# Layer 0's query factors made block by block inside the score loop of a four-layer graph attention kernel

## The chip, the cores and the metric

One core of one Trainium2 chip runs the kernel. The time is that of the device, in microseconds (us), for one execution. TensorE multiplies matrices, VectorE and ScalarE compute elementwise (ScalarE also functions), GpSimd computes elementwise from SBUF, and SyncE issues the DMAs of this kernel, all in one queue that is spread over 16 DMA engines.

## The reference, cut to what matters

`x` is 6144x128, `adj` a 6144x6144 matrix of 0 and 1 (int32). Four layers follow one another, each `x = x + attention(relu(layernorm(x)))` over all 6144 rows. The change touches layer 0 only:

```python
h = jnp.maximum(_layernorm(x, axis=-1), 0.0)
anchor_adj = jnp.einsum('md,de,ne->mn', h, weight, input)
scores = jnp.where(adj > 0, anchor_adj, NEG_PAD)
atten = jax.nn.softmax(scores / TEMPERATURE, axis=1)
x = x + atten @ input
```

`input` is here both the keys and the values. Layers 1 to 3 have scores that are a sum of one number of the row and one of the column, under a leaky relu, with the same mask.

## The kernel before, in words

**Layer 0** works on 16 blocks of 384 queries (`BLOCKS_A`, `WA`). Scores are held transposed, 128 keys on the partitions and 384 queries along the row; two key tiles make a pair, 24 pairs (`PAIRS`) a block, 384 steps (`STEPS_A`) in all. A step is one pair n = 24 b + t:

- TensorE, `gen` (lines 388 to 403): the score product, for each of the two key tiles `key_hi` x `g_hi`, `key_hi` x `g_lo`, `key_lo` x `g_hi` (L400, L401, L402) into a PSUM pair, two pairs deep. `g` = the query factor, `weight^T relu(layernorm(x))^T` of the block, split in a high half (rounded to the short fp32 format) and a low half, the rest. Keys are split the same way.
- VectorE, `evac` (L804): adds the mask and writes the pair into one of 28 slots of `arena` (`HELD`); `keep_max` (L815) keeps the running maximum over the keys.
- When a block's 24 pairs are through, the maximum goes over the partitions: VectorE L820, TensorE L411 (`row_max_t`), VectorE L824, TensorE L419 (`row_max_b`), ScalarE L616 (`spread_max`, into `max_all`).
- GpSimd then subtracts it from each held pair (L337), ScalarE takes the exp (L626, `exps`), and TensorE multiplies with the values (`av`, L428). These run 27 steps (`LAG`) behind `gen` on TensorE and 26 on ScalarE. VectorE's `take` (L837, L841) divides and adds to `x` for block b - 2 at t = 3.
- ScalarE, `edges` (L609): turns an adjacency load of four key tiles (two steps) into bytes. It is done two loads ahead (`CONV_LEAD`), in ScalarE's loop ahead of that step's `spread_max` and exp. SyncE loads adjacency into three buffers (`load_adj`, L244) and stores the byte mask for the later layers (`store_mask`, L248), every third load.

Each engine's order is written out by hand: one Python loop over n for each engine, and semaphores between them. An engine executes its own stream strictly in order.

**Ahead of this loop** all query factors are made. SyncE issues four weight loads, three broadcast loads of the attention vectors, `x` in four parts, all keys (3 MB), three adjacency loads. Then for groups of 768 queries, from the last to the first: `moments` on VectorE (L733, L737, L740), the square root on ScalarE (L546), reciprocal and shift on VectorE (L772, L774), normalising on ScalarE (L593), transposes on TensorE (L351), relu on ScalarE (L552), the product with `weight` on TensorE (`g_rows`, L374), high half on ScalarE (L582), low half on VectorE (L757). 14 of the 16 factors are stored to DRAM (`g_scr`, L257) and loaded again one block ahead during the loop (`load_g`, L251). VectorE splits all keys in two instructions (`split_keys`, L720 and L723). The values are loaded last (L259), in one DMA whose pieces are 512 bytes, as `U0` has a 129th column.

**Layers 1 to 3** (L487, L924) follow. `turn` numbers their transposed groups, and those of layer 0 with them.

Of the kernel before, what the change touches and what calls it, by code (L numbers as in the profile page):

```python
# [50 lines left out]
CONSTS = 3  # L51
X_LOADS = 4
STAGED = 8
# [27 lines left out]
def program(nc, x_in, adj_in_d, inp_nat, inp_t, w_in, a_in, mask_scr, g_scr, out_d):  # L81
    ctx = ExitStack()
    with ctx:
# [29 lines left out]
        Wraw = stagef[:, ADJ:ADJ + 4 * D].rearrange("p (l f) -> p l f", l=4)  # L113
        a_rows = stagef[:, ADJ + 4 * D:ADJ + 4 * D + LAYERS * 2 * D].rearrange("p (l f) -> p l f", l=LAYERS)
        w_dot = stagef[:, ADJ + (4 + LAYERS * 2) * D:ADJ + (5 + LAYERS * 2) * D]
# [4 lines left out]
        part_max = h_blk[:, 0:WA]  # L120
        max_c = sb("max_c", [P, SUB_A], F32)
# [8 lines left out]
        shift = sb("shift", [P, SLOTS, SUB_G], F32)  # L130
# [23 lines left out]

        def av_bank(b):
            return 6 + b % 2 if b < BLOCKS_A - 1 else 0
# [4 lines left out]
        def max_of(b):  # L161
            return max_all[:, :] if b < BLOCKS_A - 1 else last_max[:, 1, :]


        x_in_s = [sem(f"x_in{i}") for i in range(X_LOADS)]
        key_in, val_in, w_in_s, consts = (sem(n) for n in ("key_in", "val_in", "w_in", "consts"))
        dve_pro, key_split, wx_ready = sem("dve_pro"), sem("key_split"), sem("wx_ready")
        stat_ready, aggr_ready, var_ready, std_ready, shift_ready, rc_ready, h_ready, tr_ready, hT_ready = (
            sem(n) for n in ("stat_ready", "aggr_ready", "var_ready", "std_ready", "shift_ready", "rc_ready", "h_ready",
                             "tr_ready", "hT_ready"))  # L170
        g_ready, g_half, g_made, g_in = sem("g_ready"), sem("g_half"), sem("g_made"), sem("g_in")
        g_staged = sem("g_staged")
        g_stored = [sem(f"g_stored{i}") for i in range(2)]
# [34 lines left out]
        def g_slot(b):  # L208


            if b >= STAGED:
                return key_lo[:, (b - STAGED) * 2 * WA:(b - STAGED + 1) * 2 * WA]
            return G[:, (b % 2) * 2 * WA:(b % 2 + 1) * 2 * WA]

        def turn(k, q):

            return k * BLOCKS_G + (q if k else BLOCKS_G - 1 - q)
# [13 lines left out]
        def _(sp):  # L231
            for i in range(4):
                sp.dma_start(Wraw[:, i, :], w_in[i]).then_inc(w_in_s, 16)
            for i in range(LAYERS):
                sp.dma_start(a_rows[:, i, :], a_in[i].to_broadcast([P, 2 * D])).then_inc(w_in_s, 16)
            for i in range(X_LOADS):
                rows = slice(TILES - (i + 1) * TILES // X_LOADS, TILES - i * TILES // X_LOADS)
                sp.dma_start(X[:, rows, :], x_in[:, rows, :]).then_inc(x_in_s[i], 16)
            sp.dma_start(third[2], inp_t).then_inc(key_in, 16)
# [10 lines left out]
            def load_g(b):  # L250
                sp.dma_start(G[:, (b % 2) * 2 * WA:(b % 2 + 1) * 2 * WA].bitcast(F32), g_scr[b]).then_inc(g_in, 16)  # L251

            for m in range(3):
                load_adj(m)
            for b in range(BLOCKS_A - 1, 1, -1):
                sp.wait_ge(g_made, BLOCKS_A - b)
                sp.dma_start(g_scr[b], g_slot(b).bitcast(F32)  # L257
                             ).then_inc(g_staged if b >= STAGED else g_stored[b % 2], 16)
            sp.dma_start(U0[:, :, 0:D], inp_nat).then_inc(val_in, 16)  # L259
            sp.wait_ge(g_staged, 16 * (BLOCKS_A - STAGED))  # L260
            for s in g_stored:
                sp.wait_ge(s, 16 * (STAGED // 2 - 1))
            sp.wait_ge(g_made, BLOCKS_A)
            sp.sem_inc(g_in, 2 * 16)
# [60 lines left out]
        def _(pool):  # L325
# [4 lines left out]
            pool.memset(one_row[:, :], 1.0).then_inc(consts, 1)  # L330

            for n in range(STEPS_A):
# [9 lines left out]
        def _(pe):  # L342
# [12 lines left out]
            def project(l, q, hT, banks=4):  # L355

                for i in range(2):
                    pe.wait_ge(hT_ready, 2 * ((l + 1) * BLOCKS_G + q) + i + 1)
# [8 lines left out]
            def g_rows(q):  # L367

                for b in (2 * q + 1, 2 * q):
                    i = BLOCKS_A - 1 - b  # L370
                    pe.wait_ge(hT_ready, 2 * turn(0, q) + 2)
                    if i >= 2:
                        pe.wait_ge(g_made, i - 1)
                    pe.matmul(bank(2 + b % 2, WA), Wraw[:, 0, :], third[1][:, b * WA:(b + 1) * WA],  # L374
                              start=True, stop=True).then_inc(g_ready, 1)
# [12 lines left out]
            def gen(n):  # L388

                b, t = n // PAIRS, n % PAIRS  # L390
                if t == 0:
                    pe.wait_ge(g_in, 16 * (b + 1))
# [708 lines left out]
```

## Time and profile before

| what | value |
|---|---|
| runs shown | 2739.78, 2743.40, 2741.07 us; median 2741.07 |
| profiled execution | 2740.76 us, its span 2739.0 us |
| TensorE busy | 2617.4 us of the span (96%) |
| VectorE, ScalarE, GpSimd busy | 2189.9, 757.3, 666.8 us |
| layer 0's loop | first score product at 62.27 us, first value product at 117.66 us |

All times are microseconds from the start of the span. PE is TensorE, DVE VectorE, ACT ScalarE, POOL GpSimd, SPq SyncE's queue. "arena<-ps" tells what an instruction writes and reads. An engine's busy time is worth something only where another waits for it: TensorE is at 96%, so the profile has to say which of the remaining stretches has TensorE waiting, and for whom.

### The profile page before, as it was taken

The page shows a single profiled execution, that of the slowest core. Times are in us where ns is not written, and L with a number is a line of the kernel's source. Part 1 is how long each engine was busy: PE and PEld are TensorE (multiplying, and loading weights), DVE is VectorE, ACT ScalarE, POOL GpSimd, SP SyncE. Part 2 cuts the span into 40 slices and gives each one's busy share as a digit, 9 for nine tenths or more (in the row PEclk, how much of TensorE's full clock was granted, in tenths as well). Part 3 has the DMA queues.
Part 4 walks back from the last instruction along what each step waited for, and adds up shares of the span by engine and source line. Part 5 has one row for each costly group of instructions (what it writes and reads, how often), then busy time and mean ns, then how long its engine had stood idle before and what let it go on. Part 6 is the DMA issues. An engine that isn't in the chain of part 4 may idle for free.

```text
span 2739.0 us, 53181 instructions
## 1 busy us (share of the span) xinstructions
PE 2617.4 (96%) x21506; PEld 2575.7 (94%) x21506; DVE 2189.9 (80%) x3080; ACT 757.3 (28%) x987; POOL 666.8 (24%) x379
## 2 busy tenths in 40 slices
PE   4799999999999998999999979999999989999998
PEld 2699999999999997999999969999999879999998
DVE  6988888888888876888888858888888778887887
ACT  5565556665556653000000010111010110000000
POOL 0377667777667760000000000000000000000000
PEclk8999999999999999999999989999999989999999
DMA  6866766666666610222222212222222212222222
GB/s 251 300 222 202 219 197 199 218 219 202 220 196 198 211 63 19 70 71 72 69 71 69 72 50 70 70 70 70 70 70 70 70 53 70 70 71 77 80 70 81
DMA packets 69659, 329.72 MB, mean 120 GB/s; under 512 B 6320, under 2 KB 7216, under 8 KB 68784
## 3 DMA queue, kind: packets, MB, share of 16 engines
q1 hardware_dynamic: 69424, 326.26, 36.4%
q8 instruction: 187, 3.06, 0.5%
q14 instruction: 48, 0.39, 0.0%
HBM read 279.84 MB, written 46.40 MB: 119 GB/s over the span
## 4 chain that ended last, share of the span: by engine, by line
PE 91%; DVE 4%; issue 2%; POOL 2%; ACT 1%; DMA 1%; DVEq 0%; SPq 0%; POOLq 0%; ACTq 0%
PE ps L487 57%; PE ps L428 18%; PE ps L401 4%; PE ps L400 4%; PE ps L402 4%; POOL arena L337 2%; PE ps L361 1%; PE ps L364 1%; DVE arena L804 1%; PE ps L351 1%; DMA stage<-adj_dram 0%; DVE stats L733 0%; PE ps L419 0%; ACT arena L593 0%; DVE arena L924 0%
## 5 line engine op out<-in xcount | busy, mean ns | idle before, releaser
L924 DVE SCALAR_TENSOR_TENSOR arena<-arena,T,key_hi 128x768 f32<-128x768 uint8 (+1 forms) x1152 | 1144.0, 1016 | 271.7 <-PE ps L487 266.9
L487 PEld LDWEIGHTS ps<-U,arena 128*128 128x128 f32 x9216 | 1035.5, 192 | 21.3 <-issue 11.8
L487 PE MATMUL ps<-U,arena 128*128 128x129 f32 x9216 | 1037.5, 276 | 18.1 <-DVE arena L924 18.1
L337 POOL TENSOR_TENSOR arena<-arena,max_all 128x768 f32<-128x768 f32 x360 | 644.5, 1842 | 332.7 <-ACT max_all L616 332.7
L428 PE MATMUL ps<-U,arena 128*128 128x129 f32 x4608 | 572.8, 275 | 2.0 <-ACT arena L626 2.0
L428 PEld LDWEIGHTS ps<-U,arena 128*128 128x128 f32 x4608 | 563.9, 191 | 2.5 <-issue 1.7
L487 PEld LDWEIGHTS ps<-stage,arena 128*128 128x128 f32 x4608 | 518.6, 192 | 14.7 <-issue 8.6
L487 PE MATMUL ps<-stage,arena 128*128 128x129 f32 x4608 | 519.8, 276 | 12.2 <-DVE arena L924 12.2
L804 DVE SCALAR_TENSOR_TENSOR arena<-stage,ps 128x768 f32<-128x768 uint8 x384 | 365.9, 953 | 153.2 <-PE ps L402 152.0
L815 DVE TENSOR_TENSOR ps<-ps,arena 128x768 f32<-128x768 f32 x352 | 340.2, 966 | 12.1
L609 ACT ACTIVATE stage<-stage 128x1536 uint8<-128x1536 int32 x192 | 282.5, 1472 | 218.8 <-DVE arena L804 191.7
L626 ACT ACTIVATE arena<-arena 128x768 f32<-128x768 f32 x384 | 311.1, 834 | 99.3 <-POOL arena L337 99.2
L400 PE MATMUL ps<-G,key_hi 128*128 128x384 f32 x768 | 294.2, 383 | 12.8 <-DVE arena L804 10.7
L401 PE MATMUL ps<-G,key_hi 128*128 128x384 f32 x768 | 262.2, 341 | 0.0
L402 PE MATMUL ps<-G,key_lo 128*128 128x384 f32 x768 | 260.8, 340 | 0.0
L400 PEld LDWEIGHTS ps<-G,key_hi 128*128 128x128 f32 x768 | 146.8, 191 | 20.5 <-DVE arena L804 16.3
L649 ACT ACTIVATE arena<-arena (+1 forms) x24 | 20.2, 844 | 511.7 <-DVE arena L902 511.6
L401 PEld LDWEIGHTS ps<-G,key_hi 128*128 128x128 f32 x768 | 146.9, 191 | 0.0
L402 PEld LDWEIGHTS ps<-G,key_lo 128*128 128x128 f32 x768 | 145.2, 189 | 0.0
L546 ACT ACTIVATE rstd<-var 128x6 f32<-128x6 f32 x32 | 6.5, 206 | 391.2 <-DVE var L740 391.2
L552 ACT ACTIVATE arena<-ps 128x384 f32<-128x384 f32 x64 | 30.7, 486 | 215.9 <-PE ps L351 215.8
L654 ACT ACTIVATE arena<-arena 128x768 f32<-128x768 f32 x8 | 6.8, 844 | 236.4 <-DVE arena L961 236.4
(102 smaller groups left out, 794.8 us busy)
## 6 DMA issues: line engine op xcount, KB each, us to landing
stage<-adj_dram SPq DMA_DIRECT2D x192, 768.0 KB, 5.0
key_hi<-mask_scr SPq DMA_DIRECT2D x96, 1152.0 KB, 5.8
mask_scr<-stage SPq DMA_DIRECT2D x64, 576.0 KB, 6.4
G<-g_scr SPq DMA_DIRECT2D x14, 384.0 KB, 3.2
X<-x_dram SPq DMA_DIRECT2D x4, 768.0 KB, 9.1
arena<-keys_dram SPq DMA_DIRECT2D x1, 3072.0 KB, 17.5
g_scr<-key_lo SPq DMA_DIRECT2D x8, 384.0 KB, 2.8
U<-values_dram SPq DMA_DIRECT2D x1, 3072.0 KB, 15.3
```

Source lines behind the costliest of these rows:

```text
L337: pool.tensor_tensor(held(n), held(n), max_of(b).unsqueeze(1).to_broadcast([P, 2, WA]), ALU.subtract).then_inc(sub_done, 1)
L400: pe.matmul(o, key_hi[:, c], g_hi, start=True, stop=False)
L401: pe.matmul(o, key_hi[:, c], g_lo, start=False, stop=False)
L402: mm = pe.matmul(o, key_lo[:, c], g_hi, start=False, stop=True)
L428: mm = pe.matmul(bank(av_bank(b), 512)[:, c * E:(c + 1) * E], held(n)[:, q, c * P:(c + 1) * P], U0[:, 2 * t + q, :], start=(t == 0 and q = ...
L487: mm = pe.matmul(bank(2 * s + c // 3, 512)[:, (c % 3) * E:(c % 3 + 1) * E], pring[:, j % RING, c * P:(c + 1) * P], U_of[l][:, j, :], start ...
L552: act.activation(hT[:, i * WA:(i + 1) * WA], bank(4 + i, WA), ACT.Relu, accum_out=hs_part[:, ds(2 * q + i, 1)]).then_inc(hT_ready, 1)
L609: act.activation(edge[:, c % 2, (m % 3) * GROUP * WA:(m % 3 + 1) * GROUP * WA], adjb[:, m % 3, :], ACT.Sign).then_inc(edge_made, 1)
L626: act.activation(held(n), held(n), ACT.Exp, scale=1.0 / (TEMPERATURE * UNIT)).then_inc(exp_done, 1)
L804: dve.scalar_tensor_tensor(out=held(n), in0=edge[:, c % 2, k * 2 * WA:(k + 1) * 2 * WA].rearrange("p (q w) -> p q w", q=2), scalar=1.0, in ...
L815: dve.tensor_tensor(run_max if t < PAIRS - 1 else last_max, run_max, held(n), ALU.max).then_inc(max_done, 1)
L924: dve.scalar_tensor_tensor(out=pring[:, j % RING, :].rearrange(two, h=2), in0=R[:, ds(q * WG, WG)].rearrange(two, h=2), scalar=T[:, j:j + ...
```

## The change

The factors are no longer made ahead of the loop. Factor 0 is made at the start; factor b + 1 during block b, one set of instructions on each engine, put into the loops at fixed steps (`G_STEPS`). `g_scr`, its stores and loads and the storage in `key_lo` are gone.

- VectorE: `g_moments(b + 1)` after pair 4 of block b, `g_shifts` after pair 9, `g_low` after pair 18.
- GpSimd: the inverse square root, as a power and one Newton step (`roots_g`), for factor b + 2 ahead of its subtraction of pair 3 of block b; for factor 1 between its key chunks. Factor 0 takes ScalarE's square root as before.
- ScalarE: `g_normal` at step 10, `g_relus` at 12, `g_high` at 16.
- TensorE: `g_turn` after `gen` of step 11, `g_rows` after `gen` of step 14.
- Keys come in eight chunks of six tiles, into the last eight slots of `arena`; ScalarE rounds a chunk to `key_hi`, GpSimd subtracts to get `key_lo`.
- Loads are issued in another order, and the values in four parts. The weights of layers 1 to 3 lie in `U0` until the values come.

```diff
+KEY_CHUNK = 6
+KEY_CHUNKS = TILES // KEY_CHUNK
+VAL_LOADS = 4
+G_STEPS = 4, 11, 14, 16, 18
...
@@ block.sync
+            load_x(0, 0, SUB_A)
+            sp.dma_start(w0[:, :], w_in[0]).then_inc(w0_in, 16)
+            load_keys(0)
+            load_adj(0)
+            for i in range(LAYERS):
+                sp.dma_start(Wraw[:, i, :], w_in[1 + i]).then_inc(w_in_s, 16)
+                sp.dma_start(a_rows[:, i, :], a_in[i].to_broadcast([P, 2 * D])).then_inc(w_in_s, 16)
+            load_keys(1)
+            load_adj(1)
+            load_x(1, SUB_A, 2 * SUB_A)
+            load_keys(2)
+            load_adj(2)
+            load_keys(3)
             for m in range(BLOCKS_A * GROUPS):
                 b, g = m // GROUPS, m % GROUPS
                 if m >= 3:
                     load_adj(m)
+                if 3 <= m < 7:
+                    load_keys(m + 1)
+                if 7 <= m < 7 + VAL_LOADS:
+                    load_values(m - 7)
+                if m == 11:
+                    load_x(2, 2 * SUB_A, TILES)
                 if m >= 5 and (m - 5) % 3 == 0:
                     store_mask((m - 5) // 3)
-                if g == 5 and 0 < b < BLOCKS_A - 1:
-                    sp.wait_ge(scores_ready, b * PAIRS + 1)
-                    load_g(b + 1)
...
@@ block.gpsimd
+            def roots_g(b):
+
+                v, y, z = var[:, 0, 0:SUB_A], rstd_g[:, :], z_g[:, :]
+                pool.wait_ge(g_var, b + 1)
+                own = Tally(g_pow, (b - 1) * 4)
+                own.inc(pool.tensor_tensor(y, v, neg_half[:, :], ALU.pow))
+                own.wait(pool)
+                own.inc(pool.tensor_tensor(z, y, y, ALU.mult))
+                own.wait(pool)
+                own.inc(pool.tensor_tensor(z, z, v, ALU.mult))
+                own.wait(pool)
+                own.inc(pool.tensor_scalar(z, z, -0.5, 1.5, ALU.mult, ALU.add))
+                own.wait(pool)
+                pool.tensor_tensor(y, y, z, ALU.mult).then_inc(g_rstd, 1)
+
+            for k in range(KEY_CHUNKS):
+                cols = slice(k * KEY_CHUNK * P, (k + 1) * KEY_CHUNK * P)
+                pool.wait_ge(key_high, k + 1)
+                pool.tensor_tensor(key_lo[:, cols], raw_keys(k), key_hi[:, cols].bitcast(F32),
+                                   ALU.subtract).then_inc(key_split, 1)
+                if k == 3:
+                    roots_g(1)
 
             for n in range(STEPS_A):
                 b, t = n // PAIRS, n % PAIRS
                 if t == 0:
                     pool.wait_ge(max_spread, b + 1)
+                if t == 3 and b + 2 < BLOCKS_A:
+                    roots_g(b + 2)
                 if b < BLOCKS_A - 1 or t % 2 == 0:
                     pool.tensor_tensor(held(n), held(n), max_of(b).unsqueeze(1).to_broadcast([P, 2, WA]),
                                        ALU.subtract).then_inc(sub_done, 1)
...
@@ block.tensor
+            def g_turn(b):
+
+                pe.wait_ge(g_norm, b + 1)
+                for c in range(SUB_A):
+                    mm = pe.transpose(bank(g_bank(b), WA)[:, c * P:(c + 1) * P], h_g[:, c * P:(c + 1) * P],
+                                      identF[:, :])
+                mm.then_inc(g_tr, 1)
+
+            def g_rows(b):
+
+                pe.wait_ge(g_relu, b + 1)
+                pe.matmul(bank(g_bank(b), WA), w0[:, :], hT_g, start=True, stop=True).then_inc(g_ready, 1)
...
             for n in range(STEPS_A + LAG):
+                b, t = n // PAIRS, n % PAIRS
                 if n < STEPS_A:
                     gen(n)
+                if b < BLOCKS_A - 1 and t == G_STEPS[1]:
+                    g_turn(b + 1)
+                if b < BLOCKS_A - 1 and t == G_STEPS[2]:
+                    g_rows(b + 1)
...
@@ block.scalar
+            def g_normal(b):
+
+                act.wait_ge(g_shift, b + 1)
+                for c in range(SUB_A):
+                    mm = act.activation(h_g[:, c * D:(c + 1) * D], X[:, b * SUB_A + c, :], ACT.Identity,
+                                        scale=rstd_g[:, c:c + 1], bias=shift[:, c:c + 1])
+                mm.then_inc(g_norm, 1)
...
             for n in range(STEPS_A + LAG):
+                b, t = n // PAIRS, n % PAIRS
                 m = n // 2 + CONV_LEAD
                 if n % 2 == 0 and m < BLOCKS_A * GROUPS:
                     edges(m)
+                if b == 0 and 2 * t % KEY_CHUNK == 0 and 2 * t // KEY_CHUNK + 2 < KEY_CHUNKS:
+                    keys_high(2 * t // KEY_CHUNK + 2)
+                if b < BLOCKS_A - 1 and t == G_STEPS[0] + 6:
+                    g_normal(b + 1)
+                if b < BLOCKS_A - 1 and t == G_STEPS[1] + 1:
+                    g_relus(b + 1)
+                if b < BLOCKS_A - 1 and t == G_STEPS[3]:
+                    g_high(b + 1)
                 if n % PAIRS == 2 and PAIRS <= n < STEPS_A + PAIRS:
                     spread_max(n // PAIRS - 1)
                 if 0 <= n - LAG + 1 < STEPS_A:
                     exps(n - LAG + 1)
...
@@ block.vector
+            def g_moments(b):
+
+                for c in range(SUB_A):
+                    mm = dve.bn_stats(stats[:, c, :], X[:, b * SUB_A + c, :])
+                mm.then_inc(g_stat, 1)
+                dve.wait_ge(g_stat, b + 1)
+                for c in range(SUB_A):
+                    mm = dve.bn_aggr(mv[:, 0, c, :], stats[:, c, :])
+                mm.then_inc(g_aggr, 1)
+                dve.wait_ge(g_aggr, b + 1)
+                dve.tensor_scalar(var[:, 0, 0:SUB_A], mv[:, 0, 0:SUB_A, 1], EPS, None, ALU.add).then_inc(g_var, 1)
...
+            g_low(0)
             for n in range(STEPS_A):
                 b, t = n // PAIRS, n % PAIRS
                 evac(n)
                 keep_max(n)
+                if b < BLOCKS_A - 1 and t == G_STEPS[0]:
+                    dve.wait_ge(x_in_s[1 if b == 0 else 2], 16)
+                    g_moments(b + 1)
+                if b < BLOCKS_A - 1 and t == G_STEPS[0] + 5:
+                    g_shifts(b + 1)
+                if b < BLOCKS_A - 1 and t == G_STEPS[4]:
+                    g_low(b + 1)
                 if t == 0 and b >= 1:
                     row_max_c(b - 1)
                 if t == PAIRS - 1:
                     row_max_p(b)
                 if t == LAG - PAIRS and b >= 2:
                     take(b - 2)
```

## Rows read from the trace of the kernel before

**Rows 1.** The page: the chain that ended last, by engine.

```profile
PE 91%; DVE 4%; issue 2%; POOL 2%; ACT 1%; DMA 1%; DVEq 0%; SPq 0%; POOLq 0%; ACTq 0%
```

**Rows 2.** Windows: busy us of PE, PEld, DVE, ACT, POOL; granted clock, DMA share, GB/s.

```profile
0.00:8.00 8.00, 0.00 (x0) 0.00 (x0) 0.00 (x0) 1.28 (x1) 0.84 (x7) 1.00 0.37 103
10.00:28.00 18.00, 7.09 (x24) 5.12 (x25) 13.64 (x90) 11.54 (x36) 0.00 (x0) 1.00 1.01 424
...
58.90:71.50 12.60, 10.00 (x35) 8.24 (x34) 7.91 (x10) 5.09 (x5) 0.00 (x0) 0.64 1.01 291
...
89.09:107.19 18.10, 13.04 (x60) 9.84 (x60) 17.79 (x20) 8.91 (x7) 0.00 (x0) 1.00 0.96 331
...
150.00:944.00 794.00, 794.00 (x5965) 792.12 (x5964) 647.05 (x733) 479.49 (x498) 574.45 (x322) 1.00 0.65 207
```

**Rows 3.** Timeline of the start: start us, us, engine, line, instruction [idle before, releaser].

```profile
9.27 0.23 DVE L707 COPY WX<-stage 128x128 f32<-128x128 f32 x1 [9.27 <-DMA stage<-a_dram]
...
16.30 2.42 ACT L593 ACTIVATE arena<-X,shift,rstd 128x128 f32<-128x128 f32 x6
...
62.27 0.66 PE L400 MATMUL ps<-G,key_hi 128*128 128x384 f32 x1 [2.07 <-SPq L264]
...
110.47 1.49 ACT L609 ACTIVATE stage<-stage 128x1536 uint8<-128x1536 int32 x1 [1.80 <-DMA stage<-adj_dram]
...
114.23 0.49 ACT L616 ACTIVATE max_all<-ps 128x384 f32<-128x384 f32 x1 [2.27 <-PE ps L419]
...
114.73 1.28 ACT L626 ACT_TABLE_LOAD   x1
114.80 12.53 POOL L337 TENSOR_TENSOR arena<-arena,max_all 128x768 f32<-128x768 f32 x7 [113.18 <-ACT max_all L616]
...
117.66 1.58 PE L428 MATMUL ps<-U,arena 128*128 128x129 f32 x12 [1.37 <-ACT arena L626]
```

**Rows 4.** Chain near 933 us (three transposes), then timeline of the prologue's factor products.

```profile
933.18 0.33 PE ps L411 x3
...
37.70 1.53 PE L374 MATMUL ps<-arena,stage 128*128 128x384 f32 x4
```

**Rows 5.** Timeline at the first block boundary, then at the one near 230 us.

```profile
121.33 0.97 DVE L815 TENSOR_TENSOR ps<-ps,arena 128x768 f32<-128x768 f32 x1
...
124.95 1.50 PE L428 MATMUL ps<-U,arena 128*128 128x129 f32 x12
...
231.12 19.72 POOL L337 TENSOR_TENSOR arena<-arena,max_all 128x768 f32<-128x768 f32 x11 [15.72 <-ACT max_all L616]
...
238.22 0.94 DVE L804 SCALAR_TENSOR_TENSOR arena<-stage,ps 128x768 f32<-128x768 uint8 x1
239.20 0.97 DVE L815 TENSOR_TENSOR ps<-ps,arena 128x768 f32<-128x768 f32 x1
...
242.39 1.50 PE L428 MATMUL ps<-U,arena 128*128 128x129 f32 x12
```

**Rows 6.** Timeline of the prologue: one set of moments of six tiles on VectorE.

```profile
13.86 1.25 DVE L733 BATCH_NORM_STATS2 stats<-X 128x6 f32<-128x128 f32 x6
...
15.26 0.51 DVE L737 BATCH_NORM_AGGREGATE mv<-stats 128x2 f32<-128x6 f32 x6
15.80 0.17 DVE L740 TENSOR_SCALAR var<-mv 128x6 f32<-128x6 f32 x1
```

**Rows 7.** Timeline of the prologue: GpSimd's small operations.

```profile
0.31 0.11 POOL L1091 MEMSET const-bfloat16-1.0<- 128x1 bf16 x1
...
0.75 0.20 POOL L326 MEMSET identF<- 128x128 f32 x1 [0.29 <-POOLq L1091]
...
1.19 0.29 POOL L328 TENSOR_SCALAR_AFFINE_SELECT identF<-identF 128x128 f32<-128x128 f32 x1 [0.24 <-POOL identF L326]
```

**Rows 8.** Timeline, then window, of TensorE after an idle stretch (columns as in rows 2).

```profile
77.84 0.44 PE L400 MATMUL ps<-G,key_hi 128*128 128x384 f32 x1 [1.61 <-DVE arena L804]
...
77.00:83.00 6.00, 5.15 (x18) 4.28 (x18) 5.90 (x7) 2.97 (x2) 0.00 (x0) 0.72 0.99 364
```

More of the change, by code:

```diff
@@ L129, in program @@
         rstd = sb("rstd", [P, SLOTS, SUB_G], F32)
-        shift = sb("shift", [P, SLOTS, SUB_G], F32)
+        shift = sb("shift", [P, SUB_A], F32)
+        rstd_g = sb("rstd_g", [P, SUB_A], F32)
+        neg_half = sb("neg_half", [P, SUB_A], F32)
+        z_g = sb("z_g", [P, SUB_A], F32)
+        w0 = sum_b
         B = sb("B", [P, TILES], F32)
@@ L153, in held, with raw_keys @@
             return S[:, 2 * (n % HELD):2 * (n % HELD) + 2, :]
+        def raw_keys(k):
+            n = HELD - KEY_CHUNKS + k
+            return arena[:, n * 2 * WA:(n + 1) * 2 * WA]
         def av_bank(b):
@@ L231, in _, with load_x, load_keys, load_values @@
         def _(sp):
[L232 to L239, printed above, removed]
+            def load_x(i, first, last):
+                sp.dma_start(X[:, first:last, :], x_in[:, first:last, :]).then_inc(x_in_s[i], 16)
+            def load_keys(k):
+                cols = slice(k * KEY_CHUNK * P, (k + 1) * KEY_CHUNK * P)
+                sp.dma_start(raw_keys(k), inp_t[:, cols]).then_inc(key_in[k], 16)
+            def load_values(i):
+                rows = slice(i * TILES // VAL_LOADS, (i + 1) * TILES // VAL_LOADS)
+                if i == 0:
+                    sp.wait_ge(wx_ready, 1)
+                sp.dma_start(U0[:, rows, 0:D], inp_nat[:, rows, :]).then_inc(val_in[i], 16)
             def load_adj(m):
@@ L365, in project @@
                               start=True, stop=True).then_inc(s_ready, 1)
[L367 to L375, printed above, removed]
-            for i in range(BLOCKS_G + 1):
-                q = BLOCKS_G - 1 - i
-                if q >= 0:
-                    if i >= 1:
-                        pe.wait_ge(hT_ready, 2 * i)
-                    transposes(0, q, h_all[:, q * WG:(q + 1) * WG])
-                if i == 0:
-                    pe.wait_ge(w0_ready, 1)
-                else:
-                    g_rows(q + 1)
+            def g_turn(b):
[7 more added lines that the diff above has]
+                pe.matmul(bank(g_bank(b), WA), w0[:, :], hT_g, start=True, stop=True).then_inc(g_ready, 1)
             def gen(n):
@@ L626, in exps @@
                 act.activation(held(n), held(n), ACT.Exp, scale=1.0 / (TEMPERATURE * UNIT)).then_inc(exp_done, 1)
-            for m in range(CONV_LEAD):
-                edges(m)
+            act.wait_ge(g_var, 1)
+            act.activation(rstd_g[:, :], var[:, 0, 0:SUB_A], ACT.Sqrt).then_inc(g_std, 1)
+            g_normal(0)
+            keys_high(0)
+            g_relus(0)
+            g_high(0)
+            edges(0)
+            keys_high(1)
+            edges(1)
             for n in range(STEPS_A + LAG):
+                b, t = n // PAIRS, n % PAIRS
                 m = n // 2 + CONV_LEAD
@@ new lines, in g_shifts, with g_low @@
+            def g_shifts(b):
+                if b == 0:
+                    dve.wait_ge(g_std, 1)
+                    dve.reciprocal(rstd_g[:, :], rstd_g[:, :]).then_inc(g_rstd, 1)
+                dve.wait_ge(g_rstd, b + 1)
+                dve.scalar_tensor_tensor(out=shift[:, :], in0=mv[:, 0, 0:SUB_A, 0], scalar=-1.0, in1=rstd_g[:, :],
+                                         op0=ALU.mult, op1=ALU.mult).then_inc(g_shift, 1)
+            def g_low(b):
+                dve.wait_ge(g_half, b + 1)
+                dve.tensor_tensor(g_slot(b)[:, WA:2 * WA], bank(g_bank(b), WA), g_slot(b)[:, 0:WA].bitcast(F32),
+                                  ALU.subtract).then_inc(g_made, 1)
@@ L742, in normalize @@
             def normalize(k, q, slot, h):
-                n = k * BLOCKS_G + q
+                n = turn(k, q)
                 dve.wait_ge(std_ready, n + 1)
@@ L1095 @@
     mask_scr = nc.dram_tensor("mask_scr", (BLOCKS_A, SAVES, P, SAVE * WA), U8, kind="Internal").ap()
-    g_scr = nc.dram_tensor("g_scr", (BLOCKS_A, P, 2 * WA), F32, kind="Internal").ap()
     program(nc, t["x"], t["adj"], t["values"], t["keys"], [t[f"w{i}"] for i in range(4)],
-            [t[f"a{i}"] for i in range(1, 4)], mask_scr, g_scr, out)
+            [t[f"a{i}"] for i in range(1, 4)], mask_scr, out)
     r = run_bass_kernel_spmd(nc, [{n + "_dram": a for n, a in arrays.items()}], core_ids=[0])
```

158 lines of the change are left out of this document (54 added, 104 removed).

## The prediction, made before the changed kernel was seen or run

> **What bounds the kernel now.** I read the chain of waits first: 91% of the span is TensorE [rows 1], so a microsecond of another engine counts only where TensorE waits for it. Then the windows: from 150 to 944 us (blocks 1 to 14 of layer 0) TensorE is busy 794.00 of 794.00 us at the full clock [rows 2]. There a step costs about 2.4 us of pure TensorE work, and whatever is put into its stream, or makes it wait, adds to the time one for one. VectorE is at 647 and GpSimd at 574 of the 794 us, so both have room on average; the question is when they are asked. Before that comes the timeline of the start: the first score product runs at 62.27 us, and the first value product (`av` of step 0) only at 117.66 [rows 3]. Everything ahead of it is a start with TensorE partly idle. The time is worked out against the profiled execution, 2740.8 us (span 2739.0), which lies 0.3 us under the median shown; a difference of 0.2% (5.5 us) is about what a measurement of this kernel can tell.
>
> **Term 1, the start: -39.5 us.** The query factors of all blocks, their stores and reloads and the whole-matrix key split go. Block 0 alone needs three `x` tiles, `w0` and one key chunk, so the first score product could run at about 13 us: weights landed at about 9.3 as today [rows 3], some 2.6 us of VectorE preparation on them, one low half of about 0.6. That would be 49 us earlier. But these steps run at VectorE's pace, `evac` 0.94 and `keep_max` 0.97 us [rows 5], so its 2 us of new moments and low half in block 0 are on the path, and 47 us is the upper end. Nearer is the DMA: ScalarE does `edges(15)` ahead of `spread_max(0)`, as today (110.47, then 114.23, then 117.66 [rows 3]), so the first `av` waits until adjacency load 15 has landed, and all loads of `x`, keys and values that stood in the 62 us of prologue now stand ahead of it in one queue. I count them: bytes flow from about 1.7 us (an estimate: the first issue is at 0.75). `x`, keys, `w0` and adjacency 0 to 3 are 9.5 MB, at 424 GB/s [rows 2] 22.4 us. The six small weight loads, 0.59 MB, at 103 GB/s over a share of 0.37 [rows 2], thus 278, take 2.1 us. The values, 3.15 MB in 512-byte pieces, at the 291 GB/s measured while they ran [rows 2], 10.8 us. Adjacency 4 to 15 with mask stores 0 to 3 are four rounds of 2.95 MB at the 331 GB/s of that rhythm [rows 2], 35.6 us. Together 72.6, and 0.7 for the last landing: 73.3. Then 1.49 us for `edges(15)` and the 3.43 us from `spread_max` to `av` (114.23 to 117.66): 78.2 instead of 117.66. Were every byte (25.0 MB) as slow as the 291, it would be 93 and a gain of 24.5: the lower end. GpSimd's eight key subtractions, 128x768 like those that take 1.8 us each [rows 3], 14.3 us in all, and ScalarE's eight key copies, twice the 0.49 us of 128x384 at 114.23, lie beside this and cost nothing: a chunk is due every three steps, 5.7 us, and both engines are otherwise nearly idle there. Without that cover it would be the first chunk's 2.8 us.
>
> The Trainium skill (DMA: Bandwidth & Descriptors, Specifications) gives 512 B as enough for line rate; here the load with 512 B pieces ran at 291 GB/s beside 424 for the longer ones, so the trace disagrees. By the page the values would take 7.4 us and the total would be 3 us lower. The same title's Bandwidth section advises at least 1 MiB a transfer, which speaks against key chunks of 384 KB; queued back to back, the `x`, key and adjacency loads of this trace ran at 424 together, and by the page's 341 GB/s the chunks and `x` would add some 4 us.
>
> **Term 2, TensorE's new work: +14.3 us.** Each of blocks 1 to 15 needs `g_turn` (three 128x128 transposes: 0.33 us in the chain) and `g_rows` (one f32 product over 384 columns: two of them take 1.53 us with their tail, 0.70 each with the weight load) [rows 4]. The set for block 1 falls in block 0, where TensorE idles. The other 14 stand in the saturated stretch: 14 x 1.02. The same work before the loop was in the start, already removed.
>
> **Term 3, a wait of GpSimd that TensorE pays for: +52.5 us.** This decides the sign. `roots_g(b + 2)` stands in GpSimd's stream ahead of the subtraction of pair 3 of block b. It waits for `g_moments(b + 2)`, which VectorE issues after `keep_max` of pair 4 of block b + 1. In time these are neighbours, because GpSimd works 26 steps behind VectorE. Take the boundary at 230 us [rows 5]. GpSimd starts block 1's subtractions at 231.12, 1.8 us each (seven in 12.53), and would start pair 3 at 236.6. TensorE's `av` of it runs at 242.39. VectorE begins `evac` of pair 4 at 238.22, held back by `take`, and ends `keep_max` at 239.20 + 0.97 = 240.17. Only now come the moments: six tiles cost 13.86 to 15.97, 2.11 us [rows 6], of which (1.25 + 0.51) / 6 = 0.29 a tile; three tiles less, 1.25. GpSimd, idle since 236.6, is released at 241.42. The roots are five dependent operations on 128x3 elements. No row shows one. The nearest are the small `memset`s, 0.107 us apiece when they stream, and a dependent pair, `memset` then select, 0.44 us from start to start [rows 7]; a 128x3 operation is nearer the first in size, but each waits for the one ahead like the second. I take 0.39 each, 1.95 us. Ends: 5 x 0.107 = 0.5 below, and 4 x 0.44 + 1.8 (a power as slow as the whole 128x768 subtraction) = 3.6 above. Then subtraction, exp and the hops between them, 2.8 us as for the first pair (114.80 to 117.66 [rows 3]): `av` at 241.42 + 1.95 + 2.8 = 246.17, 3.78 us after 242.39. TensorE is in order, so the scores behind this `av` wait too, and with 100% of its time taken nothing gives it back. At the first boundary there is no `take`: `keep_max` of pair 4 ends at 121.33 + 0.97 = 122.30, `av` of pair 3 stood at 124.95 and comes at 128.30, 3.35 us late. There are 14 such waits (b of 0 to 13): 3.35 + 13 x 3.78 = 52.5. With the ends of the roots it is 32 to 76.
>
> Queued behind the waiting GpSimd are all later subtractions, which catch up at 1.8 us against 2.4 a step. Behind ScalarE's waiting exp stand `edges`, two steps ahead of need, and from pair 10 on the three normalising activations (six take 2.42 us [rows 3], so 1.2), a relu and a high half of 0.49 each, 2.2 us. By then GpSimd has gained at least 5 x 0.6 = 3 us on TensorE, which covers them. VectorE's 2.3 us a block of moments, shift and low half fit into its idle time, (794 - 647) / 330 steps = 0.45 us in each. These I cost at nothing; if that cover is gone, each microsecond late is paid 14 times. The reloads of `G` and their stores (11 MB in all) leave a queue that is at 0.65 and bring nothing.
>
> **Term 4, the clock: +19.6 us.** After a wait of 1.61 us at 77.84 in the start, TensorE's granted clock fell, and over 77 to 83 us it averages 0.72: 0.28 x 6 / 0.5 = 3.4 us at the lower level, 1.2 GHz [rows 8]. In the saturated stretch it never fell. A wait of 3.8 us once a block is longer than that one, so I expect a low stretch after most of them; filled with work it costs half of 3.4, 1.7 us, and some of it falls into the wait itself: 1.4 x 14. Ends: nothing, and two stretches (48 us).
>
> **Sum.** 2740.8 - 39.5 + 14.3 + 52.5 + 19.6 = 2787.7, against the median 2788: slower by 1.7%. Layers 1 to 3 only renumber their semaphores.
>
> **Rivals.** (a) The wait is covered: GpSimd is not behind VectorE's moments, because the roots are released before about 239.6 - 1.95 = 237.6 us in that boundary. For: GpSimd's idle time, a quarter of this stretch. Against: `evac` of pair 4 only starts at 238.22, so it would need the count that it waits for to be one block earlier than I read it. Then terms 3 and 4 go: 2740.8 - 39.5 + 14.3 = 2716, faster by 0.9%. It decides from the point where the wait in term 3 is under 1.8 us a block (39.5 - 14.3 over 14). (b) The wait is there, but the start is bound by VectorE, not by DMA: 47 in place of 39.5, 2780. For: the 331 GB/s was measured with loads that waited for their buffers, so the queue may carry more. Against: its share stood at 0.96. (c) ScalarE reloads its table for the normalising or relu functions between exps: 1.28 us a load, as the one at the first exp [rows 3], two a block on the path, 14 x 2.6: 2824. Against: Copy and Sign run beside Exp in this stretch without a second load. (d) The clock does not fall: 2768. (e) The start gains only the 24.5: 2803.
>
> **Chances.** The wait of GpSimd as in term 3, with (b), (d) and (e) as its variants: 0.75; its own range, terms combined and not all at their ends at once, 2745 to 2825. (a) 0.15. (c) 0.06. Something else 0.04, mostly slower. The range takes the first case in full and part of (c), and stretches towards (a): 2735 to 2830. Faster by over 0.2%: (a) and a little of the cheap end of term 3, 0.17. Within: 0.04. Slower: 0.79.
>
> **What would show it.** Right: `av` of step 0 near 78 us behind an `edges` that waits for adjacency DMA; TensorE below 100% after that, with idle before `av` released by ScalarE's exp, some 3.8 us at pair 3 of each block, 14 times; GpSimd idle about 4.8 us, released by VectorE's variance; a PEclk below 1 after each. Wrong: TensorE busy throughout from 150 us on (then (a)); a new table load per block (then (c)); a wait of the same place under 1.8 us would already turn the sign.

## The result and the profile after

The changed kernel takes 2787.82 us in the median of its runs, against 2740.64 for the kernel before beside it: a ratio of 1.0193 [1.0129, 1.0256], slower by 1.9%. Three of its four runs lie between 2785.08 and 2787.96; the fourth took 2814.93, and the upper end of the interval comes from it. The profiled execution took 2787.68, with a span of 2785.8 us: 46.8 more than before.

**The chain.** The page's shares of the chain that ended last, by engine, are the first thing to read. Beside [rows 1], TensorE's share has fallen from 91% to 87%, and GpSimd's has risen from 2% to 3%, as have VectorE's and the DMA's by one point each.

```profile
PE 87%; DVE 5%; POOL 3%; DMA 2%; issue 2%; ACT 1%; SPq 0%; DVEq 0%; POOLq 0%; ACTq 0%
```

The page's groups say where TensorE waits: before the value product `av` (L466), for ScalarE's exp (L667).

```profile
L466 PE MATMUL ps<-U,arena 128*128 128x129 f32 x4608 | 594.7, 281 | 53.5 <-ACT arena L667 53.5
```

The view of waits between 90 and 1000 us (total, times, longest) gives the whole chain of releases with its counts: VectorE's variance releases GpSimd's first root 13 times, at most 4.9 us late, and the exp releases `av` 13 times, at most 3.5 us late. (The fourteenth wait, of the first boundary, lies just before this window.)

```profile
ACT arena L667 <- POOL arena L381: 155.7, 73, 7.4
POOL rstd_g L356 <- DVE var L771: 62.7, 13, 4.9
PE ps L466 <- ACT arena L667: 45.5, 13, 3.5
```

**The saturated stretch.** Windows of the changed kernel, in the columns of [rows 2]: the 794 us in which TensorE never rested before, and 12 us around one block boundary.

```profile
150.00:944.00 794.00, 748.98 (x5437) 739.65 (x5438) 606.64 (x768) 459.14 (x515) 549.80 (x359) 0.97 0.56 183
212.00:224.00 12.00, 8.52 (x54) 8.20 (x53) 6.70 (x14) 5.91 (x6) 10.35 (x10) 0.86 0.33 92
```

TensorE is idle for 45 of the 794 us, and its mean clock is 0.97. Around the boundary it is 0.86: 0.14 x 12 / 0.5 = 3.4 us at 1.2 GHz.

**One boundary.** The timeline of that boundary, all engines, rows of the wait alone:

```profile
203.09 5.41 POOL L381 TENSOR_TENSOR arena<-arena,max_all 128x768 f32<-128x768 f32 x3 [15.22 <-ACT max_all L657]
...
211.15 0.97 DVE L861 TENSOR_TENSOR ps<-ps,arena 128x768 f32<-128x768 f32 x1
212.03 0.67 DVE L764 BATCH_NORM_STATS2 stats<-X 128x6 f32<-128x128 f32 x3
212.73 0.31 DVE L768 BATCH_NORM_AGGREGATE mv<-stats 128x2 f32<-128x6 f32 x3
213.08 0.17 DVE L771 TENSOR_SCALAR var<-mv 128x3 f32<-128x3 f32 x1
213.33 0.85 POOL L356 TENSOR_TENSOR rstd_g<-var,neg_half 128x3 f32<-128x3 f32 x1 [4.83 <-DVE var L771]
214.25 0.19 POOL L358 TENSOR_TENSOR z_g<-rstd_g 128x3 f32<-128x3 f32 x1
...
215.08 0.19 POOL L364 TENSOR_TENSOR rstd_g<-rstd_g,z_g 128x3 f32<-128x3 f32 x1
215.24 8.92 POOL L381 TENSOR_TENSOR arena<-arena,max_all 128x768 f32<-128x768 f32 x5
217.07 0.84 ACT L667 ACTIVATE arena<-arena 128x768 f32<-128x768 f32 x1 [7.37 <-POOL arena L381]
217.97 2.95 PE L466 MATMUL ps<-U,arena 128*128 128x129 f32 x12 [3.48 <-ACT arena L667]
```

GpSimd subtracts three pairs and stops at 208.50. The moments that its roots need are only begun at 212.03, behind VectorE's `keep_max`. So it starts again with pair 3 at 215.24, and the exp and the `av` of that pair follow; TensorE has stood 3.48 us. The twelve matmuls of that `av` then take 2.95 us instead of 1.50: they run at the lower clock, which sets in 0.3 us before the wait ends and lasts 3.4 us.

**The start.** The changed kernel's timeline of it, beside [rows 3]:

```profile
13.64 1.76 DVE L799 CUSTOM_DVE_ANT_0 U<-U 128x128 f32<-128x128 f32 x1
...
16.07 0.69 PE L438 MATMUL ps<-G,key_hi 128*128 128x384 f32 x1 [6.39 <-DVE G L784]
...
63.82 1.48 ACT L650 ACTIVATE stage<-stage 128x1536 uint8<-128x1536 int32 x1 [8.16 <-DMA stage<-adj_dram]
65.70 1.48 ACT L650 ACTIVATE stage<-stage 128x1536 uint8<-128x1536 int32 x1 [0.40 <-DMA stage<-adj_dram]
...
72.78 5.34 POOL L381 TENSOR_TENSOR arena<-arena,max_all 128x768 f32<-128x768 f32 x3 [24.70 <-ACT max_all L657]
75.60 2.92 PE L466 MATMUL ps<-U,arena 128*128 128x129 f32 x12 [4.72 <-ACT arena L667]
```

The first score product is 46 us earlier and `av` of step 0 comes at 75.60 instead of 117.66, after conversions that wait for adjacency loads.

**Where the time went.** GpSimd's first subtraction of a block is a good clock hand: one each block, and visible in both traces. It splits the whole difference (the parts are rounded).

| stretch | before | after | difference |
|---|---|---|---|
| start, to GpSimd's first subtraction | 114.80 | 72.78 | -42.0 |
| from there to block 1's first | 57.61 | 65.46 | +7.9 |
| a block period after it, 13 of them | 58.73 | 64.85 | +6.12 each, +79.6 |
| the rest (layer 0's end, layers 1 to 3) | 1803.0 | 1804.5 | +1.5 |
| span | 2739.0 | 2785.8 | +46.8 |

### The profile page after: what moved, and what is told of

Read it like the earlier page. It is cut to its first block, busy times and chain, and to the rows that moved or that the text cites. A ratio compares the mean times of both kernels' runs of the same rounds, so it can differ in the third digit from the quotient of the medians.

```text
span 2785.8 us, 53168 instructions
## 1 busy us (share of the span) xinstructions
PE 2635.9 (95%) x21506; PEld 2594.2 (93%) x21506; DVE 2186.2 (78%) x3087; ACT 758.7 (27%) x972; POOL 704.6 (25%) x463
## 4 chain that ended last, share of the span: by engine, by line
PE 87%; DVE 5%; POOL 3%; DMA 2%; issue 2%; ACT 1%; SPq 0%; DVEq 0%; POOLq 0%; ACTq 0%
PE ps L532 56%; PE ps L466 16%; PE ps L438 4%; PE ps L439 4%; PE ps L440 4%; POOL arena L381 2%; DMA stage<-adj_dram 2%; PE ps L405 1%; DVE ps L861 1%; DVE arena L850 1%; PE ps L408 1%; PE ps L395 0%; ACT arena L667 0%; POOL rstd_g L356 0%; PE ps L457 0%
## 5 line engine op out<-in xcount | busy, mean ns | idle before, releaser
L532 PEld LDWEIGHTS ps<-U,arena 128*128 128x128 f32 x9216 | 1034.9, 192 | 21.2 <-issue 11.8
L532 PE MATMUL ps<-U,arena 128*128 128x129 f32 x9216 | 1036.7, 275 | 18.0 <-DVE arena L978 18.0
L466 PE MATMUL ps<-U,arena 128*128 128x129 f32 x4608 | 594.7, 281 | 53.5 <-ACT arena L667 53.5
L466 PEld LDWEIGHTS ps<-U,arena 128*128 128x128 f32 x4608 | 581.4, 197 | 62.3 <-ACT arena L667 53.5
L667 ACT ACTIVATE arena<-arena 128x768 f32<-128x768 f32 x384 | 307.9, 834 | 175.7 <-POOL arena L381 175.7
L597 ACT ACTIVATE arena<-ps 128x384 f32<-128x384 f32 x48 | 23.1, 487 | 215.7 <-PE ps L395 215.6
```

The source lines that it names most:

```text
L466: mm = pe.matmul(bank(av_bank(b), 512)[:, c * E:(c + 1) * E], held(n)[:, q, c * P:(c + 1) * P], U0[:, 2 * t + q, :], start=(t == 0 and q = ...
L532: mm = pe.matmul(bank(2 * s + c // 3, 512)[:, (c % 3) * E:(c % 3 + 1) * E], pring[:, j % RING, c * P:(c + 1) * P], U_of[l][:, j, :], start ...
L667: act.activation(held(n), held(n), ACT.Exp, scale=1.0 / (TEMPERATURE * UNIT)).then_inc(exp_done, 1)
```

## The experiments

Each is the changed kernel with the edit shown, `roots8_rows2`, `roots8_xlate` and `best` with that of `roots8` as well, timed beside the kernel before on the same chip (2742.28 us for the first four below, 2742.85, on another chip, for the other four). The theory is that of the prediction's terms 3 and 4: the roots stand in GpSimd's stream where VectorE's moments are not ready, and the lower clock comes from the waits. Its rivals: the time is spent by the new work itself (TensorE's products, VectorE's and GpSimd's operations, wherever they stand), or the clock falls for another reason.

**Roots five steps later** (`roots8`).

```diff
-                if t == 3 and b + 2 < BLOCKS_A:
+                if t == 8 and b + 2 < BLOCKS_A:
                     roots_g(b + 2)
```

> The changed kernel with GpSimd's five root operations ahead of the subtraction of pair 8 instead of pair 3; all work the same. Theory (GpSimd waits for VectorE's moments, TensorE pays once a block, and the low clock follows from that wait): by pair 8 the moments are long made, so no wait before av; a block goes from 64.85 us back to 58.71 + about 1.0, the time to about 2788 - 71 = 2717, and the granted clock stays at its upper level in the saturated stretch. Rival (the extra operations cost wherever they stand, or the low clock comes from the new TensorE work): 2750 to 2788, low clock once a block as before.

Measured: 2719.08 us (2717.8 to 2721.8), ratio 0.9921 [0.9904, 0.9937]. One number moves the changed kernel from slower by 1.9% to faster by 0.8%. The same windows, in `roots8`:

```profile
150.00:944.00 794.00, 793.72 (x5914) 785.14 (x5913) 667.99 (x825) 501.37 (x560) 595.04 (x383) 1.00 0.60 197
212.00:224.00 12.00, 12.00 (x89) 11.64 (x88) 9.93 (x12) 9.73 (x13) 12.00 (x8) 1.00 0.40 126
```

TensorE is busy throughout again, at full clock, with every operation of the new work still there. GpSimd's timeline in `roots8` shows the power with no wait ahead of it:

```profile
206.86 0.89 POOL L356 TENSOR_TENSOR rstd_g<-var,neg_half 128x3 f32<-128x3 f32 x1
```

A block period is 59.91: 1.18 over before, of the 6.12 that the changed kernel has. So at least 4.94 were the wait and the clock.

What the 1.18 is made of can be read step by step, from the start of one step's score products to the next's. In the kernel before, steps 11 and 14 take 2.41 and 2.40 us. With `g_turn` and `g_rows` in them they take 2.74 and 3.05 in the changed kernel: TensorE's new work costs 0.98 a block. In `roots8` step 11 takes 2.99 in the mean. There the `av` behind `g_turn` waits for its exp, which stands in ScalarE's stream behind the normalising, and that waits for VectorE's `shift`:

```profile
213.14 1.10 DVE L778 SCALAR_TENSOR_TENSOR shift<-mv,rstd_g 128x3 f32<-128x3 f32 x1
...
214.27 1.27 ACT L624 ACTIVATE h_blk<-X,shift,rstd_g 128x128 f32<-128x128 f32 x3 [5.08 <-DVE shift L778]
...
216.33 1.42 PEld L466 LDWEIGHTS ps<-U,arena 128*128 128x128 f32 x12 [0.19 <-ACT arena L667]
```

**Moments three steps earlier** (`moments1`), the same wait taken away from its other end: VectorE's moments move, GpSimd's roots stay at step 3.

```diff
-                if b < BLOCKS_A - 1 and t == G_STEPS[0]:
+                if b < BLOCKS_A - 1 and t == (G_STEPS[0] if b == 0 else 1):
```

> The root operations stay ahead of pair 3, but VectorE makes the moments after keep_max of pair 1 instead of pair 4 (from block 1 on; block 0 unchanged). Theory: the moments are ready about 4 us before GpSimd asks, so GpSimd waits for nothing; its 1.9 us of roots delay pair 3's exp to about 1 us before av is due. 2717, within 5. Rival (it is GpSimd's own 1.9 us, not its wait for VectorE, that TensorE pays): about 2717 + 14 x 1.9 = 2744 or more, with exp still late at pair 3.

Measured: 2718.97 us (2716.05 to 2724.82), ratio 0.9923 [0.9907, 0.9940], period 59.90. The two edits agree to well within the spread of their runs. So the distance in time of moments and roots matters, and not where GpSimd does the roots.

**Roots one step later** (`roots4`), to separate the wait from the clock.

```diff
-                if t == 3 and b + 2 < BLOCKS_A:
+                if t == 4 and b + 2 < BLOCKS_A:
```

> The root operations ahead of pair 4 instead of pair 3. GpSimd then waits about 3.0 us instead of 4.83, ends the roots at the same moment, and pair 4's av is due 2.4 us after pair 3's: a wait of TensorE of about 1.1 us a block instead of 3.48. Theory: 14 x 1.1 above the version at pair 8, about 2733, if a wait of 1.1 us leaves the clock alone; about 2752 if the clock falls after it as it does after 3.48 us. Rival (cost independent of the place): 2788.

Measured, in ten runs: 2738.35 us (2734.95 to 2742.74), ratio 0.9983 [0.9974, 0.9993]. The waits between 90 and 1000 us and the window of the stretch, in `roots4`:

```profile
POOL rstd_g L356 <- DVE var L771: 39.6, 13, 3.1
PE ps L466 <- ACT arena L667: 14.8, 14, 1.1
```

```profile
150.00:944.00 794.00, 780.98 (x5803) 769.49 (x5802) 648.08 (x812) 493.39 (x550) 581.48 (x376) 1.00 0.60 194
```

One step of distance takes 1.8 us off GpSimd's wait (4.9 to 3.1) and 2.4 us off TensorE's (3.5 to 1.1). TensorE still stops, 13 times for 1.1 us (the view's fourteenth is one of 0.7 at the last boundary, which `roots8` has too), and not once is the clock lowered for it. The period is 61.17, 1.26 over `roots8`. So a step from 1.1 to 3.5 us of wait costs 64.85 - 61.17 = 3.68: 2.4 of wait and the rest, about 1.3, for the clock. The median is 5 us over the expected 2733; 3.1 of it comes after GpSimd's first subtraction of block 14 (see "costed at nothing" below). At this place the change as a whole is level with the kernel before, within 0.2%.

**The power issued twice** (`power2`), to see whether GpSimd's time ahead of pair 3 is paid one for one.

```diff
-                own = Tally(g_pow, (b - 1) * 4)
+                own = Tally(g_pow, (b - 1) * 5)
+                own.inc(pool.tensor_tensor(y, v, neg_half[:, :], ALU.pow))
+                own.wait(pool)
                 own.inc(pool.tensor_tensor(y, v, neg_half[:, :], ALU.pow))
```

> The power (0.85 us on 128x3) is issued twice with the same operands; the result is the same. Theory: the roots lie on the path once a block behind the released wait, so 14 x 0.93 = 13 us more, 2801 (a few more or less by where the low clock falls). Rival (GpSimd has slack here and only VectorE's release counts): 2788.

Measured: 2845.78 us in the median of four runs that lie far apart (2813.81, 2835.24, 2856.33, 2864.5); the ratio 1.0302 [1.0256, 1.0348] is that of the two fastest alone, and even these are 13 and 34 over the expectation. A miss. The run profiled is that of 2856.33. Of the 13 block periods seven lie between 65.70 and 65.88, 0.94 over 64.85 in the mean, for a second power of 0.93 from start to start: there the part that was meant to be tested holds. Four are 67.4: the wait has grown to 4.4 or 4.5 us, and the lower clock lasts 6.8 us instead of 3.4 at these boundaries. The other two are 89.95. The timeline of `power2` around the first of them, VectorE and GpSimd, then ScalarE and TensorE:

```profile
217.59 37.21 POOL L383 TENSOR_TENSOR arena<-arena,max_all 128x768 f32<-128x768 f32 x21
...
232.24 22.58 DVE L780 SCALAR_TENSOR_TENSOR shift<-mv,rstd_g 128x3 f32<-128x3 f32 x1
...
254.74 0.94 DVE L852 SCALAR_TENSOR_TENSOR arena<-stage,ps 128x768 f32<-128x768 uint8 x1
...
254.85 1.26 ACT L626 ACTIVATE h_blk<-X,shift,rstd_g 128x128 f32<-128x128 f32 x3 [26.11 <-DVE shift L780]
...
256.16 0.90 PE L417 MATMUL ps<-identF,h_blk 128*128 128x128 f32 x3 [21.03 <-ACT h_blk L626]
```

VectorE's `shift`, three elements a partition, stands for 22.58 us and ends when GpSimd's row of 21 subtractions ends (217.59 + 37.21 = 254.80). ScalarE's normalising waits for it, and TensorE stops 21 us at `g_turn` for the normalised tiles. It happens again at 986.6 us. Such a wait costs a period 24 us; the four runs lie roughly where none, one, two and two of them would put them, but only this one has a trace. `shift` reads both its inputs, `mv` and `rstd_g`, from SBUF.

**The same with the moments in PSUM** (`power2_mvps`): `mean` and `variance` are kept in free columns of a PSUM bank, so that `shift` has one SBUF input. Nothing else differs from `power2`.

```diff
+        mv_g = ps[:, 4 * 512 + WA:4 * 512 + WA + 2 * SUB_A].rearrange("p (c k) -> p c k", k=2)
...
-                dve.scalar_tensor_tensor(out=shift[:, :], in0=mv[:, 0, 0:SUB_A, 0], scalar=-1.0, in1=rstd_g[:, :],
+                dve.scalar_tensor_tensor(out=shift[:, :], in0=mv_g[:, :, 0], scalar=-1.0, in1=rstd_g[:, :],
```

> The version with the power twice ran 45 us over what the added 0.93 us a block explains. In its trace the 128x3 operation that makes the shift on VectorE (two SBUF inputs) took 22.58 us at two boundaries, ending as GpSimd's row of subtractions ended, and TensorE waited 21 us for what follows. Here mean and variance of a factor lie in PSUM, so that this operation has one SBUF input; all else as in the version with the power twice. Theory (VectorE's operation is shut out while GpSimd reads SBUF back to back): the shift takes under 0.3 us everywhere, no such wait is left, and 14 x 0.93 + 2788 = 2801 remains, with runs close together. Rival (a hiccup of something else): some runs again 20 to 60 us over 2801.

Measured: 2810.34 us (2809.17 to 2811.5), ratio 1.0248 [1.0231, 1.0265]. The profiled run has no such wait, and the four runs lie within 2.4 us of each other, where three of `power2`'s four lay 21 us or more above the fastest. The group of `shift` (busy us, mean ns) in `power2_mvps`:

```profile
L781 DVE SCALAR_TENSOR_TENSOR shift<-ps,rstd_g 128x3 f32<-128x3 f32 x16 | 2.4, 151 | 0.0
```

In `roots8`, where it reads two SBUF operands, it is

```profile
L778 DVE SCALAR_TENSOR_TENSOR shift<-mv,rstd_g 128x3 f32<-128x3 f32 x16 | 15.8, 988 | 0.0
```

which is 0.99 us against 0.15 for the same arithmetic. Most of the 9 us that remain over the expected 2801 are clock: the wait is now 4.4 or 4.5 us (3.5 in the changed kernel), every second boundary has 6.8 us at the lower level instead of 3.4, and the periods alternate between about 65.9 and 67.1.

**A second `g_rows` product** (`roots8_rows2`), to price TensorE's new work.

```diff
+                pe.matmul(bank(g_bank(b), WA), w0[:, :], hT_g, start=True, stop=True)
```

> On top of the version with the roots at pair 8, the product over 384 columns that makes the query factor is issued twice; the result is the same. Theory (TensorE is saturated from block 1 on, each instruction adds): 14 x 0.64 = 9 us more, about 2728. Rival (there is slack for it): 2719. The same price then holds for the single product, and with the three transposes for the 14.3 us of term 2.

Measured: 2731.69 us (2729.66 to 2733.65), ratio 0.9961 [0.9947, 0.9975]. The period is 60.56 against 59.91, 0.65 a product, and the median 12.6 over that of `roots8`, on another chip; 14 x 0.65 = 9.1 of it is explained; the rest comes in the first block and after block 14's first subtraction. So a product put into TensorE's stream there is paid for at about its own price.

**The late `x` tiles loaded late** (`roots8_xlate`). `x` tiles 9 to 47 are needed only from block 2 on; they are loaded behind adjacency load 18, in block 1.

```diff
-                    load_x(2, 2 * SUB_A, TILES)
+                    load_x(2, 2 * SUB_A, 3 * SUB_A)
+                if m == 18:
+                    load_x(3, 3 * SUB_A, TILES)
```

> On top of the version with the roots at pair 8, 39 of the last 42 x tiles (2.6 MB) are loaded after adjacency 18 instead of ahead of adjacency 12. Theory (the start is bound by DMA through adjacency 15): adjacency 12 to 15 land 6 us earlier; VectorE then ends last, and av of step 0 moves from 75.6 to about 72.2, the time to about 2716. Rival (the start is bound by VectorE already): 2719, av of step 0 stays.

Measured: 2715.07 us (2714.49 to 2716.83), ratio 0.9902 [0.9885, 0.9918], 4.0 under the median of `roots8`. `edges(15)` stands at 70.68 in `roots8`:

```profile
70.68 1.48 ACT L650 ACTIVATE stage<-stage 128x1536 uint8<-128x1536 int32 x1 [1.75 <-DMA stage<-adj_dram]
```

It moves to 66.04, but `av` only from 75.44 to 72.69. The timeline of ScalarE and TensorE in `roots8_xlate` says why:

```profile
66.04 1.48 ACT L652 ACTIVATE stage<-stage 128x1536 uint8<-128x1536 int32 x1 [1.74 <-DMA stage<-adj_dram]
69.28 0.49 ACT L659 ACTIVATE max_all<-ps 128x384 f32<-128x384 f32 x1 [1.75 <-PE ps L459]
...
72.69 1.58 PE L468 MATMUL ps<-U,arena 128*128 128x129 f32 x12 [0.51 <-ACT arena L669]
```

The maximum no longer waits for the edges but for TensorE's turned column maxima: the DMA bound has given way to the pace of VectorE and TensorE. Rival (b) was this bound; it lies only 2.8 us behind the DMA bound (the maximum is at 72.07 in `roots8`).

**All that helped, together** (`best`): `roots8`, `roots8_xlate`, the moments in PSUM, and block 0's `g_low` ahead of the later layers' weight preparation.

> Everything together: roots at pair 8, x tiles late, the first low half ahead of the preparation of the later layers' weights on VectorE, mean and variance in PSUM. Theory: VectorE starts the block some 3 us sooner, so av of step 0 at about 69.7 us, and the shift stays under 0.3 us; about 2713. It can win nothing more in the saturated stretch. Rival (start bound elsewhere): as the version before it.

Measured: 2710.56 us (2709.74 to 2713.7), ratio 0.9882 [0.9866, 0.9899], 1.2% under the kernel before. The block period is 59.69, 0.2 under `roots8`'s and `roots8_xlate`'s, and step 11 takes 2.74 us again: with one input in PSUM `shift` is done in time. So the expectation that the saturated stretch had nothing more to give missed. The first score product stands at 10.94 instead of 16.07. `av` of step 0 missed its expected 69.7: with VectorE earlier, the adjacency load ends last again (1.85 us ahead of `edges(15)`).

```profile
66.47 1.49 ACT L653 ACTIVATE stage<-stage 128x1536 uint8<-128x1536 int32 x1 [1.85 <-DMA stage<-adj_dram]
...
71.23 1.58 PE L469 MATMUL ps<-U,arena 128*128 128x129 f32 x12 [2.76 <-ACT arena L670]
```

## Why the prediction came out as it did

The forecast was 2787.7 for the profiled execution's time, and that was 2787.68. The agreement of the sum is closer than that of its terms, and that is luck: their errors cancel.

| term | predicted | measured |
|---|---|---|
| 1, the start | -39.5 | -42.0 |
| 2, TensorE's new work, 14 x | +14.3 | 14 x 0.98 = +13.7 |
| 3, TensorE's waits | +52.5 | 2.7 + 45.5 = +48.2 |
| 4, the clock (what is left of the block periods) | +19.6 | 4.2 + 21.3 = +25.5 |
| the rest | 0 | +1.5 |

Place and cause of each term were right; the clock and the first block were mis-sized.

**Term 1, the start: mis-sized by 2.6 us.** Predicted -39.5, measured -42.1 at `av` of step 0 (75.60 for 78.2). The binding resource was the one named, adjacency DMA: the last conversions before the maximum wait for it, and `roots8_xlate`, which takes bytes out of that queue, moves it. The queue carried more than was taken: 402 GB/s between 45 and 66 us, adjacency, mask stores and `x` above all, where 331 was taken for the adjacency rounds.

```profile
45.00:66.00 21.00, 13.57 (x65) 10.46 (x65) 20.46 (x24) 6.30 (x7) 1.83 (x1) 1.00 1.04 402
```

The first score product was put at about 13 us and came at 16.07. The weights landed at 11.56 and not at about 9.3, and one of VectorE's custom operations took 1.76 us instead of 0.29 while GpSimd's second key subtraction ran. The DMA bound hid both.

**Term 2, new TensorE work: right.** Predicted 1.02 us a block, measured 0.98: 0.33 for the transposes and 0.65 for the product, which `roots8_rows2` prices at 0.65 as well. `best`, with nothing else in the way, has a period 0.96 over before.

**Term 3, GpSimd's wait: place and cause held, the size was 8% high.** Predicted 3.78 us before `av` of pair 3; measured 45.5 / 13 = 3.5 between 90 and 1000 us. GpSimd's own wait is 4.83 us, as said. Both edits that separate the moments from the roots in time remove it. The roots took 1.91 us (213.33 to 215.24) for a predicted 1.95, but not as assumed: not five times 0.39, but a power of 0.85 (0.92 to the next start) and four small ones 0.27 apart. That the sum agreed is luck. The bound from below, 5 x 0.107, was far off: a dependent operation never came near the streaming price.

**Term 4, the clock: right in kind, low in size.** Predicted 1.4 us a block from one low stretch of 3.4 us. There is one such stretch a block, but only 0.3 us of it falls into the wait, so (3.4 - 0.3) / 2 = 1.6 is to be paid, and 6.12 - 0.98 - 3.5 = 1.64 is left in the period. `roots4` shows that it hangs on the length of the wait: with 1.1 us there is none.

**The first block: mis-sized.** Predicted 1.0 + 3.35 + 1.4 = 5.8, measured 7.9, of which 0.98 is new work, 2.67 the wait at pair 3 and 4.2 the clock. There were two low stretches, of 6.8 and 3.4 us, not one of 3.4. The wait, and windows of the two stretches in the columns of [rows 2]:

```profile
88.30 2.95 PE L466 MATMUL ps<-U,arena 128*128 128x129 f32 x12 [2.67 <-ACT arena L667]
```

```profile
72.78:80.28 7.50, 4.68 (x19) 4.71 (x20) 0.90 (x1) 5.02 (x5) 5.34 (x3) 0.60 0.78 286
...
86.00:92.00 6.00, 3.70 (x17) 3.70 (x18) 1.59 (x2) 4.01 (x5) 6.00 (x4) 0.72 0.24 38
```

The first holds the wait ahead of the first `av`, 4.72 us, and what follows it (mean clock 0.60), the second lies about the wait at pair 3 (0.72). The prediction had the first `av`'s delay in the start alone, and costed no clock for it.

**What was costed at nothing.** ScalarE's and GpSimd's key work did not move the DMA-bound end of the start, as said, but VectorE's preparation beside it was longer (the 1.76 us above). VectorE's 2.3 us a block were free in the changed kernel, apart from the moments that term 3 prices, but only because there was slack behind them: `shift` took 0.72 us in the median and up to 0.77, instead of 0.15; in `roots8` its 1.1 us cost TensorE 0.2 a block, and with another 0.93 us of GpSimd work ahead it stood 22.58. The step that failed is "fit into its idle time": it set a busy time against an idle time and left out that another engine can lengthen the operation. Whether the run of 2814.93 had one of the 21 us waits isn't known, as no trace shows that run; its 27 us over the others would fit one. What follows GpSimd's first subtraction of block 14 took 1.5 us more where nothing was expected. TensorE is at the lower clock there for 64.9 us in the changed kernel and 58.3 before; over the ten traces this goes from 58.3 to 70.8, and the stretch from 1803.0 to 1809.0 with it. So it is likely the clock; why the clock differs there is not shown.

**Rivals.** (a) fell as it stood, since the count is the one read, but its time, 2716, is near what `roots8` and `moments1` gave when they made its condition true (2719). (b) fell, as adjacency ends last in the changed kernel. (e) fell: the start gained 42, not 24.5. (c) fell: no table load per block. (d) fell, and `roots4` shows a wait at which it would hold. The sign was to turn at a wait of 1.8 us a block; with 1.1 us, `roots4` is 0.17% faster than before, close to level, and no run lies between 1.1 and 3.5.

## What to carry to other kernels

When an operation is put into an in-order stream, write down at which time its producer runs and at which time its consumer's queue reaches it, not which block or step number they carry: here GpSimd runs some 26 steps behind VectorE, and "two blocks ahead" was no lead at all. Put such an operation where its producer is long done and the queue still has slack ahead of its first use, as `roots8` does, and not at the earliest step that its dependence allows. Then read the loads for bytes that nobody needs before the first bound passes, and keep small VectorE operations with two SBUF inputs away from long GpSimd rows.

## What the runs showed of the hardware

**VectorE shut out by GpSimd.** `shift` (128x3) takes 0.15 us with one input in PSUM, 0.72 in the median of the changed kernel and 0.99 in the mean of `roots8`, with both in SBUF while GpSimd subtracts, and twice over 20 in `power2`. The Trainium skill (SBUF — State Buffer, Who interferes with whom) says that VectorE's second pair of ports is shared with GpSimd under an exclusive lock, which the first to issue holds for its whole instruction. The short waits agree with this: no longer than one subtraction of 1.8 us. The long one doesn't: in `power2` it outlasted twelve whole subtractions, issued back to back, and ended with the row, both times. `power2_mvps` and `best`, with one operand in PSUM, bring it back to 0.15; what makes VectorE lose its turn twelve times in one block and not in the next was not found.

**The clock after short waits.** In a stretch at 2.4 GHz, a TensorE wait of 1.1 us once in 61 us left the granted clock at 1.00 (`roots4`); with waits of 3.5 us there were 3.4 us at 1.2 GHz at each boundary, from 0.3 us before the wait's end; with 4.5 us it was 3.4 and 6.8 in turn (`power2_mvps`). In the 21 us wait of `power2` the clock fell after 4.4 us, and came back 3.8 us after the wait's end.

**Small GpSimd operations.** On 128x3 elements a power takes 0.85 us and a product 0.19, or 0.27 from start to start when each waits for the last.
